# Attention times U with both parts of U in one moving operand of 512 columns

**Profile.** The page is one execution under the profiler, slowest core; times in us unless marked ns, Lnnn a source line. Parts: engine busy times, 40 slices in busy tenths (PEclk is TensorE's granted clock), DMA queues, the critical chain, the costliest instruction groups (busy, mean ns, idle before and its releaser), DMA issues.

```text
span 114.8 us, 3106 instructions
## 1 busy us (share of the span) xinstructions
PE 109.6 (95%) x854; PEld 106.0 (92%) x854; DVE 87.6 (76%) x349; ACT 86.0 (75%) x349; POOL 65.5 (57%) x106
## 2 busy tenths in 40 slices
PE   6996999999999989999999999999999999999991
PEld 6894999899998989999999999999999999989980
DVE  1019888569889697797979797977979786979973
ACT  4006925997948979898989789898989888997330
POOL 2005735855362965775676578657756766259341
PEclk9999999999999999999999999999999999999999
DMA  3999999960000200031005000400310050013034
GB/s 102 271 276 412 427 389 409 410 248 3 0 6 0 91 0 3 6 128 55 0 0 183 0 0 16 166 0 0 139 44 0 0 183 3 0 60 123 0 137 137
DMA packets 6391, 12.70 MB, mean 111 GB/s; under 512 B 624, under 2 KB 3184, under 8 KB 6256
## 3 DMA queue, kind: packets, MB, share of 16 engines
q1 hardware_dynamic: 6096, 12.36, 29.5%
q10 hardware_dynamic: 288, 0.26, 0.7%
HBM read 8.42 MB, written 2.10 MB: 92 GB/s over the span
## 4 chain that ended last, share of the span: by engine, by line
PE 76%; DVE 7%; ACT 6%; DMA 5%; issue 2%; SPq 1%; POOL 1%; ACTq 0%; DVEq 0%
PE o_ps L416 8%; PE o_ps L418 7%; PE o_ps L417 7%; PE s_ps L416 7%; PE s_ps L417 7%; PE s_ps L418 7%; PE g_ps L476 6%; DMA wqt_sb<-in_wq_p 5%; PE f_ps L506 4%; ACT probs L690 4%; PE g_ps L489 3%; PE f_ps L416 2%; PE g_ps L430 2%; PE s_ps L602 1%; DVE wq_mean L1056 1%
## 5 line engine op out<-in xcount | busy, mean ns | idle before, releaser
L690 ACT ACTIVATE probs<-s_ps,neg_max,rstd 128x77 f32<-128x77 f32 x112 | 45.4, 428 | 4.0 <-DVE neg_max L927 3.9
L817 POOL TENSOR_TENSOR probs<-probs,recip 128x308 f32<-128x308 f32 x27 | 19.0, 703 | 23.4 <-DVE recip L933 23.4
L690 ACT ACTIVATION_READ_ACCUMULATOR probs<-s_ps,neg_max,rstd 128x1 f32 x112 | 24.3, 217 | 0.0
L416 PE MATMUL o_ps<-u_hi,pt_hi 128*128 128x256 f32 (+1 forms) x80 | 22.7, 284 | 0.2 <-DVE pt_lo L938 0.2
L418 PE MATMUL o_ps<-u_lo,pt_hi 128*128 128x256 f32 (+1 forms) x80 | 22.4, 280 | 0.0
L417 PE MATMUL o_ps<-u_hi,pt_lo 128*128 128x256 f32 (+1 forms) x80 | 22.3, 279 | 0.0
L416 PE MATMUL s_ps<-a_hi,xt_hi 128*128 128x308 f32 x64 | 22.1, 345 | 0.0
L418 PE MATMUL s_ps<-a_lo,xt_hi 128*128 128x308 f32 x64 | 19.4, 303 | 0.0
L417 PE MATMUL s_ps<-a_hi,xt_lo 128*128 128x308 f32 x64 | 19.4, 303 | 0.0
L416 PEld LDWEIGHTS o_ps<-u_hi,pt_hi 128*128 128x128 f32 (+1 forms) x80 | 15.0, 188 | 0.6 <-DVE pt_lo L938 0.6
L417 PEld LDWEIGHTS o_ps<-u_hi,pt_lo 128*128 128x128 f32 (+1 forms) x80 | 15.1, 189 | 0.0
(11 more groups left out here) (190 smaller groups left out, 271.3 us busy)
## 6 DMA issues: line engine op xcount, KB each, us to landing
xt_sb<-in_xt_p SPq DMA_DIRECT2D x4, 512.0 KB, 12.0
x_sb<-in_x_p SPq DMA_DIRECT2D x4, 512.0 KB, 13.0
x_sb<-x_tr SPq DMA_DIRECT2D x7, 256.0 KB, 2.4
out<-y_sb SPq DMA_DIRECT2D x6, 256.0 KB, 2.3
wqt_sb<-in_wq_p SPq DMA_DIRECT2D x4, 256.0 KB, 6.4
wo_sb<-in_wo_p SPq DMA_DIRECT2D x1, 1024.0 KB, 10.5
wk_sb<-in_wk_p SPq DMA_DIRECT2D x1, 512.0 KB, 4.0
wv_sb<-in_wv_p SPq DMA_DIRECT2D x1, 512.0 KB, 8.6
```

The lines of the kernel that those rows point to most:

```text
L416: pe.matmul(out_ap, hi, rhs_hi, start=first, stop=False)
L690: e = act.activation(probs_of(t)[:, par, h * TK:(h + 1) * TK], s_ps[:, 2 * par + half, (h - half * H // 2) * TK:(h - half * H // 2 + 1) * TK],
L817: pool.tensor_tensor(rows, rows, recip[:, par, hs].unsqueeze(2).broadcast_to([P, H // 2, TK]), ALU.mult).then_inc(probs_ready, 1)
```

**Old kernel.**

| what | value |
|---|---|
| time, median of 3 runs | 116.61 us (116.36 to 116.66) |
| span of the profiled execution, first to last instruction | 114.8 us |
| TensorE (PE) busy | 109.6 us, 95% |
| weight loads (PEld) busy | 106.0 us, 92% |
| VectorE (DVE) busy | 87.6 us, 76% |
| ScalarE (ACT) busy | 86.0 us, 75% |
| GpSimd (POOL) busy | 65.5 us, 57% |
| mean granted TensorE clock | 0.998 |

**Reference program.**

```python
x = x + xattn(layernorm(x), ctx)          # 8 heads of 128, 77 keys per batch
x = x + ffn(layernorm(x))

def xattn(x, context):
    q, k, v = heads(x @ Wq) * SCALE, heads(context @ Wk) * SCALE, heads(context @ Wv)
    attn = softmax(einsum('bqhc,bkhc->bhqk', q, k))
    return einsum('bhqk,bkhc->bqhc', attn, v).reshape(B, Tq, 1024) @ Wo + bo

def ffn(x):
    shared = square(relu(x @ Ws1)) @ Ws2
    prob = trunc(top-2 softmax of x @ Wr)  # zero unless a gate is exactly 1
    return shared + routed experts weighted by prob
```

**Patch.** U is kept in one tile, with the high and the low part of each chunk side by side. The new `two` multiplies the high part of the probabilities with all 512 columns, so that hi x hi lands in the left half of the bank `o_ps` and hi x lo in the right half, and then adds lo x hi to the left half: two matmuls per chunk for three. `attended` adds the right half to x + bo into a new tile `x_half`, waits for that, and adds the left half. The feed-forward product keeps its three matmuls; its operands lie in one tile as well.

```diff
-        u_hi = sb("u_hi", [P, B, KC, D], F32R)
-        u_lo = sb("u_lo", [P, B, KC, D], F32R)
+        u_sb = sb("u_sb", [P, B, KC, 2, D], F32R)
...
+        x_half = sb("x_half", [P, D])
...
+            def two(out_ap, hi, lo, rhs, first, last):
+
+                pe.matmul(out_ap, hi, rhs.rearrange("p i d -> p (i d)"), start=first, stop=False)
+                return pe.matmul(out_ap[:, 0:D], lo, rhs[:, 0, :], start=False, stop=last)
...
-                    mm = three(o_ps[:, 0:D], pt_hi[k, c * P:(c + 1) * P], pt_lo[k, c * P:(c + 1) * P],
-                               u_hi[k, par, c, :], u_lo[k, par, c, :], c == 0, c == KC - 1)
+                    mm = two(o_ps[:, :], pt_hi[k, c * P:(c + 1) * P], pt_lo[k, c * P:(c + 1) * P],
+                             u_sb[k, par, c, :, :], c == 0, c == KC - 1)
...
-                dve.tensor_tensor(x1_of(t, par), o_ps[:, 0:D], xb_sb[:, par, :], ALU.add).then_inc(x1_ready, 1)
+                dve.tensor_tensor(x_half[:, :], o_ps[:, D:2 * D], xb_sb[:, par, :], ALU.add).then_inc(half_ready, 1)
+                dve.wait_ge(half_ready, t + 1)
+                dve.tensor_tensor(x1_of(t, par), o_ps[:, 0:D], x_half[:, :], ALU.add).then_inc(x1_ready, 1)
```

More of the change, by code:

```diff
@@ L98, in program @@
         ws2_sb = sb("ws2_sb", [P, D])
-        ws2_hi = sb("ws2_hi", [P, D], F32R)
-        ws2_lo = sb("ws2_lo", [P, D], F32R)
+        ws2_hl = sb("ws2_hl", [P, 2, D], F32R)
         ident = sb("ident", [P, P])
@@ L221, in program @@
         probs_ready = sem("probs_ready")
-        xb_ready = sem("xb_ready")
+        xb_ready, half_ready = sem("xb_ready"), sem("half_ready")
         pt_done, g_done = sem("pt_done"), sem("g_done")
@@ L495, in ffn_rows @@
                 pe.wait_ge(ptlo_last, t + 1)
-                return three(f_ps[:, 0:D], pt_hi[:, KC * P:], pt_lo[:, KC * P:], ws2_hi[:, :], ws2_lo[:, :], True, True)
+                return three(f_ps[:, 0:D], pt_hi[:, KC * P:], pt_lo[:, KC * P:], ws2_hl[:, 0, :], ws2_hl[:, 1, :], True, True)
             def ffn(t, par):
@@ L612, in _ @@
             pe.wait_ge(h2_ready, LAST)
-            pe.matmul(f_ps[:, 0:D], pt_hi[:, KC * P:], ws2_hi[:, :], start=True, stop=False)
-            pe.matmul(f_ps[:, 0:D], pt_lo[:, KC * P:], ws2_hi[:, :], start=False, stop=False)
-            pe.matmul(f_ps[:, 0:D], pt_hi[:, KC * P:], ws2_lo[:, :], start=False, stop=True).then_inc(last_ready, 1)
+            three(f_ps[:, 0:D], pt_hi[:, KC * P:], pt_lo[:, KC * P:], ws2_hl[:, 0, :], ws2_hl[:, 1, :], True, True).then_inc(last_ready, 1)
             late_logits(LAST - 1, g_sb)
@@ L710, in hi_of_u @@
                 act.wait_ge(u_ready[b], i + 1)
-                act.activation(u_hi[:, b, 2 * i:2 * i + 2, :].rearrange("p c d -> p (c d)"), u_bank[b, i][:, :], ACT.Copy).then_inc(uhi_ready[b], 1)
+                act.activation(u_sb[:, b, 2 * i:2 * i + 2, 0, :], u_bank[b, i][:, :].rearrange("p (c d) -> p c d", c=2), ACT.Copy).then_inc(uhi_ready[b], 1)
             def centre_wq(h, count):
@@ L742, in _ @@
             act.wait_ge(ulast_ready, 1)
-            act.activation(u_hi[0:KLAST, :, KC - 1, :], last_bank[0:KLAST, :].rearrange("p (b d) -> p b d", b=B),
+            act.activation(u_sb[0:KLAST, :, KC - 1, 0, :], last_bank[0:KLAST, :].rearrange("p (b d) -> p b d", b=B),
                            ACT.Copy).then_inc(ulasthi_ready, 1)
@@ L746, in _ @@
             act.wait_ge(ws2_in, 16)
-            act.activation(ws2_hi[:, :], ws2_sb[:, :], ACT.Copy).then_inc(ws2hi_ready, 1)
+            act.activation(ws2_hl[:, 0, :], ws2_sb[:, :], ACT.Copy).then_inc(ws2hi_ready, 1)
             step(1, 1)
@@ L857, in _ @@
             pool.wait_ge(ws2hi_ready, 1)
-            pool.tensor_tensor(ws2_lo[:, :], ws2_sb[:, :], ws2_hi[:, :].bitcast(F32), ALU.subtract).then_inc(ws2lo_ready, 1)
+            pool.tensor_tensor(ws2_hl[:, 1, :], ws2_sb[:, :], ws2_hl[:, 0, :].bitcast(F32), ALU.subtract).then_inc(ws2lo_ready, 1)
             for i in range(1, 4):
@@ L1043, in lo_of_u @@
                 dve.wait_ge(uhi_ready[b], i + 1)
-                at = (slice(None), b, slice(2 * i, 2 * i + 2), slice(None))
-                dve.tensor_tensor(u_lo[at], u_bank[b, i][:, :].rearrange("p (c d) -> p c d", c=2), u_hi[at].bitcast(F32),
+                cs = slice(2 * i, 2 * i + 2)
+                dve.tensor_tensor(u_sb[:, b, cs, 1, :], u_bank[b, i][:, :].rearrange("p (c d) -> p c d", c=2), u_sb[:, b, cs, 0, :].bitcast(F32),
                                   ALU.subtract).then_inc(ulo_ready[b], 1)
@@ L1101, in _ @@
             dve.wait_ge(ulasthi_ready, 1)
-            dve.tensor_tensor(u_lo[0:KLAST, :, KC - 1, :], last_bank[0:KLAST, :].rearrange("p (b d) -> p b d", b=B),
-                              u_hi[0:KLAST, :, KC - 1, :].bitcast(F32), ALU.subtract).then_inc(ulastlo_ready, 1)
+            dve.tensor_tensor(u_sb[0:KLAST, :, KC - 1, 1, :], last_bank[0:KLAST, :].rearrange("p (b d) -> p b d", b=B),
+                              u_sb[0:KLAST, :, KC - 1, 0, :].bitcast(F32), ALU.subtract).then_inc(ulastlo_ready, 1)
             dve.wait_ge(x_in[1], 16)
```

**Predicted.** It took a tight loop through VectorE and TensorE as the bound: +0.47 - 0.05 us less slack, say 0.38 us per tile, 5.3 us over 14 tiles, plus 0.47 us at the end, about +5.5 us: 122.1 us, range 120.3 to 123.2.

**Effect.** The kernel now needs 4.0% more time.

The changed kernel took 121.36 us (median of 4 runs, 120.52 to 121.41), the kernel before 116.48 us beside it (116.11 to 116.66): a ratio of 1.0395, 95% interval 1.0364 to 1.0426, so 4.9 us slower. The profiled execution took 121.39 us, with a span of 119.5 us and a mean granted TensorE clock of 0.995 (before: 0.998).

A forecast was written before the change was run, and what follows sets the result against it.

The forecast's parts named there:

- The tight loop: VectorE runs gapless from attention-result addition to second split, TensorE loads at once: a loop with the whole period, 5.25 us.
- The size of the addition: The second VectorE addition, ahead of the first split, costs 0.42 us plus about 0.05 us hand-over: 0.47 us.
- The saving on TensorE: One attention matmul in three removed: a chunk falls from 0.36 to about 0.35 us, five chunks by 0.05 us.
- Two waits of which the larger counts: TensorE also waits some 0.25 us at the turn of x1; this overlaps the second-split wait, the larger counts.
- The loss per tile and the number of tiles: Each tile loses +0.32 to +0.42 us, say 0.38; over 14 tiles that is 5.3 us.
- about 0.04 us of slack: Slack at the second split, up to 0.1 us that the rows can't exclude, is subtracted from the loss per tile.
- The end and the sum: Behind the last tile the added 0.47 us counts once more, minus little; together about +5.5 us, 122.1 us.

**Why the forecast of a loss was right, and which of its terms were off.**

The main cause, shown: the second VectorE addition, 0.46 us per tile, stands in a loop through VectorE and TensorE that had almost no slack. VectorE adds x + bo to the attention result, which makes x1, and then writes the low parts of the next tile's probabilities in two instructions, the first and the second split; TensorE needs the second split to start its FFN and attention products; the attention result starts VectorE again. In the steady tiles VectorE's half of the loop, from the addition to the second split, grew from 2.27 us (64.72 to 66.99 before) to 2.65 us (66.66 to 69.31 after), while TensorE's half, from the second split to the next addition, stayed as it was: 2.98 us (61.74 to 64.72) and 2.99 us (63.67 to 66.66). With the wide operand kept and a single addition the kernel took 116.37 us, as before the change (ratio 0.9982, 0.9953 to 1.0011). With both additions kept and the wide matmuls undone in four chunks of five it took 121.15 us, as after it.

- **The tight loop.** The forecast read from the timeline that VectorE runs without a gap from the addition to the second split, and that TensorE takes that split 0.05 us after its end. It held, but for less than 0.1 us of slack. An extra addition of the same size behind x1, in twelve of the sixteen tiles, made the kernel before 3.8 us slower (120.27 us), although x1 itself came no later; an addition of that size in VectorE's idle time, ahead of its wait, cost nothing measurable (116.51 us, ratio 1.0013, 0.998 to 1.0045). VectorE was busy for 76% of the span and waited 9.7 us in all for attention results, and still the loop through it set the pace: work behind the wait is in the loop, work ahead of it isn't.

- **The size of the addition.** It was put at 0.42 us and a hand-over of 0.05 us, 0.47 us in all. In the trace after, the first addition starts at 66.66 and ends at 67.08, the second starts at 67.11 and ends at 67.53: 0.45 to 0.46 us from start to start. An instruction with no wait on the one ahead overlaps it, though: after the second addition the next starts at 67.46, 0.07 us before its end. The Trainium skill's page "VectorE: DVE Perf Modes" (section "The TRN2 errata") states that (N + 151) / 0.96 ns held for a float32 addition of two tensors at 512 and 2048 elements; worked out for 256 columns, that is an estimate of 424 ns. The trace agrees, with a mean of 425 ns for each of the two additions of a tile, though one operand of each lies in PSUM.

- **The saving on TensorE failed.** The forecast took 0.01 us off each chunk, 0.05 us per tile, from two pitches rounded to 0.12 and 0.14 us, as if each matmul carried a fixed cost that a merged one pays once. (Its 0.02 us for 52 columns would even give 0.22 us for 512 columns, not the 0.23 us that it wrote.) In the chains of waits the attention of one tile took 1.77 us with fifteen matmuls of 256 columns (62.82 to 64.59 before) and 1.77 us with five of 512 and five of 256 (64.75 to 66.52 after). That is 0.118 us for 256 columns and 0.236 us for 512; 308 columns took 0.141 us (nine scores from 60.67 to 61.94 before). It is 0.46 ns per column each time, with no fixed part that these figures could show. The run with the wide operand and one addition shows it in the time: 0.1 us less than before, within its interval, where 0.05 us in sixteen tiles would be 0.8 us. The Trainium skill's page "TensorE: Matmul & The Clock Gate" (section "Back-to-back issue gap") states, for an isolated matmul on a warm array, a gap of N / 2.4 + 2.5 ns, and for a stream of weight loads and matmuls about 131 ns per matmul of 512 columns. By the formula a merge saves 2.5 ns per chunk, an estimate of 0.2 us in all, which is too little to see here; but neither its 109 and 216 ns for 256 and 512 columns nor the 131 ns are what these float32r matmuls took, 118 and 236 ns at a granted clock of 1.00 in these stretches, and the measurement decides.

- **Two waits of which the larger counts.** TensorE was expected to wait at the turn of x1 (its transposes on TensorE) and at the second split, with one delay showing in both. In the trace after, each takes a part: the turn of x1 grew from 0.22 to between 0.33 and 0.43 us, the first FFN product from between 0.19 and 0.22 to between 0.38 and 0.39 us. Together that is about the growth of the period, 0.36 to 0.37 us. Where an extra addition behind x1 left x1 on time and delayed only VectorE's later work, the whole wait moved to the second split, and the period was 5.59 us for 5.61 us. So in the steady tiles VectorE's order sets the total, and it isn't the sum of two separate losses. At both ends it is otherwise: in the steps of tiles 1 and 14 the weights of the turn waited 0.58 and 0.56 us for x1 itself, and nothing like it stands in the kernel before.

```profile
34.66 0.20 PEld L493 LDWEIGHTS g_ps<-ident,x_tr 128*128 128x128 f32 x2 [0.58 <-DVE x_tr L967]
...
106.18 0.20 PEld L493 LDWEIGHTS g_ps<-ident,x_tr 128*128 128x128 f32 x2 [0.56 <-DVE x_tr L967]
```

- **The loss per tile and the number of tiles.** Forecast were 0.38 us in each of 14 tiles, 5.3 us; measured were 4.56 us. The step held in the steady part: nine tiles (3 to 11) lost 0.37 us each, and the first two 0.42 us. But that 0.37 us stands so near to 0.38 us is partly luck, as two errors cancel. It is the addition's 0.46 us less some 0.09 us of slack, with no saving on TensorE; the forecast had a saving of 0.05 us and, by its own sum, about 0.04 us of slack. Nor did the slack lie where it was looked for, at the second split: there TensorE's first FFN product already took 0.19 to 0.22 us before the change, where it takes 0.12 us when the split is early (tile 13, below). So TensorE, which the forecast read as without a pause, already lost 0.07 to 0.1 us per tile to the second split. The slack lay in VectorE's own order, where 0.46 us more made the way from the addition to the second split only 0.38 us longer.

  The step failed for three tiles. Tile 2 lost 0.08 us: there the first split waited for ScalarE, for 0.31 us, before the change as after it, so a later VectorE cost next to nothing (first the kernel before, then the one after):

```profile
39.54 0.69 DVE L948 TENSOR_TENSOR pt_lo<-g_ps,pt_hi 128x512 fp32r<-128x512 f32 x1 [0.31 <-ACT pt_hi L676]
```

```profile
39.94 0.69 DVE L950 TENSOR_TENSOR pt_lo<-g_ps,pt_hi 128x512 fp32r<-128x512 f32 x1 [0.31 <-ACT pt_hi L678]
```

  Tiles 12 and 13 lost 0.15 and 0.12 us: VectorE no longer makes the statistics of later tiles between the two splits, an operation of 0.41 us, and so the second split is early. The chain of waits after the change shows it in tile 13, where the turn of x1 still waits and the FFN product doesn't:

```profile
101.00 0.33 PE g_ps L493 x2
...
102.61 0.47 PE f_ps L510 x4
103.08 0.12 PE f_ps L415
```

- **The end and the sum.** Behind the 14 tiles another 0.47 us was forecast, "minus little", and the lag of x1 grew by 0.42 us over tiles 14 and 15 (4.98 - 4.56). The last VectorE instruction came 4.97 us later than before (117.99 for 113.02), and the medians differ by 4.9 us. The forecast's own terms, 5.3 and 0.47 us, add up to 5.8 us; its 5.5 us takes off 0.3 us more, for which it gives no row. The main error of size is that the loss per tile was carried over all 14 tiles, though three of them have slack in VectorE's order: some 0.8 us.

**What to carry to other kernels.**

Merging matmuls by a wider operand can save only what each matmul costs beside its columns, which here was too little to measure, so compare the time of a whole group at two widths before counting on it. What the merge moves to another engine is priced by its place: follow that engine's order from the wait to the instruction that releases TensorE again, and everything put in between lengthens the tile by what exceeds the slack of that stretch (0.46 us less 0.09 us here), however idle the engine is on average. Price it stage by stage, as first and last tiles of a pipeline have other work in that order.

**What the runs showed of the hardware.**

Float32r matmuls of 256, 308 and 512 columns, one behind the other and each with its own weight load, cost 0.46 ns per column (0.118, 0.141 and 0.236 us) at a granted clock of 1.00 in these stretches, the 2.4 GHz level; a fixed cost per matmul doesn't show. On VectorE, an addition that waits by a semaphore for the one ahead of it starts 0.03 us after that one's end (67.11 for 67.08), where an instruction without a wait starts 0.07 us before it (67.46 for 67.53). So from start to start it is 0.45 us with the wait and 0.35 us without.
